# Moving VectorE's small operations to GpSimd and ScalarE, and grouping TensorE's value products by two, in a three-layer attention kernel

## The chip, the cores and the metric

The kernel runs on one core of a Trainium2 chip. TensorE (PE) multiplies matrices, VectorE (DVE) and ScalarE (ACT) read its results, GpSimd (POOL) works on SBUF alone in this kernel, and SyncE (SP) issues DMAs. The metric is device time in microseconds (us), lower is better. The kernel before takes 3939.44 us, the median of 3 runs (3933.48 to 3941.12).

## The reference, cut to what matters

Eight images of 128 channels and 1024 tokens go through three layers. Each is a normalisation, a projection to q, k and v for 8 heads of 16 channels, an attention, an output projection and a residual sum:

```python
x = conv(x)                      # group norm; softmax(q k^T / 4) v; (x + proj) / sqrt(2)
t = tokens(x)
t = t + attn(layer_norm(t))      # causal mask; softmax(q k^T / 4) v; proj + b
n = layer_norm(t)
n = n + conv3(n) + pos_b         # depthwise, 3 taps along the tokens
q, k, v = split(n @ W + b)
logits = q k^T / sqrt(128)
idx = top_k(logits, 16)          # of the 1024 keys of each query
t = t + softmax(logits[idx]) v[idx] @ Wo + b
```

The three are called conv, attn and ffn below. Each has 64 heads (8 images of 8), so there are 192 heads in all.

## The kernel before

All 192 heads run one after another in the order of the list `ORDER`: 15 conv, 8 attn, 11 conv, then six groups "ffn, attn, attn, conv", then groups "ffn, attn, conv" until the conv heads run out, then "ffn, attn", and at last ffn heads alone. A head has 8 slots, one for each tile of 128 keys. The engines have no queue of their own to choose from: five lists (`TENSOR_ORDER`, `SCALAR_ORDER`, `VECTOR_ORDER`, `POOL_ORDER`, `SYNC_ORDER`) give every job a nominal time in slots, and each engine runs its jobs in the order of these times, waiting on semaphores as they come. So a job that waits holds up everything behind it on its engine.

A head's scores are made twice. First by queries (`score_tile`, line 942): TensorE fills one of two PSUM buffers of 128 queries by 1024 keys, and VectorE finds the row's maximum. For conv and attn that is one pass (`tile_max`, L818, shorter for attn's triangle). For ffn it is the selection of the 16 largest: four passes per tile, called a, b, c and d (L822 the 8 largest, L829 remove them, L833 the next 8, L837 remove them), and ScalarE turns what was removed into a mask (L688). The maxima are negated and split into two bf16 parts (`negate`, L849 and L851), TensorE turns them into two rows (`max_rows`, L951), and ScalarE copies the rows beside the queries (L693).

Then the scores are made by keys (`score_block`, L968): blocks of 128 keys by 512 queries go into the two halves of one PSUM buffer, an ffn block gets its mask by four more products (L974), ScalarE takes the exponential (L683) into a ring of four tiles, and TensorE makes the value products (`values`, L987): for each key tile four products of 17 columns of v, side by side in `o_acc`. The 17th column is the sum. The values of slot s come at nominal time s + 2.8, `LAG` = 2 slots behind their block.

At a head's end ScalarE copies `o_acc` (L700), TensorE transposes it (`turn`, L994), ScalarE copies it into `rows` (L706), VectorE inverts the sums (`invert`, L856), and GpSimd multiplies (`normalise`, L619).

After a layer's last head of an image comes an epilogue: transposes of the mix (L1001, L713), projection (L1007), and the residual sum into `stream` (`residual`: ScalarE for conv, L719, VectorE for attn and ffn, L869). Before a layer's first head of an image comes a prologue: group norm, or a layer norm (L1015 to L640, with `variance_out` on VectorE, L896), for ffn the 3-tap convolution (`convolve_own` on ScalarE, L746, `convolve_others` on VectorE, L900 and L902), the q, k and v projections (L1048, L1053, L1060), v copied out with its bias (`v_out`: VectorE for conv and ffn, L909), and q and k split into three bf16 parts by ScalarE and GpSimd in turn (L777 to L658) and stored by DMA. All small results of TensorE share one PSUM bank, `side`; TensorE waits until it is emptied before it fills it again.

VectorE's passes between two ffn heads are spread over the slots by a table of weights: `slot_weight` says how long a slot of each kind is taken to be, `pass_cost` how long a pass is. The fill of a score tile stands 1.3 slots ahead of its pass.

## Time and profile before

| | before |
|---|---|
| median of 3 runs | 3939.44 us |
| the profiled execution | 3936.23 us |
| its span, first to last instruction | 3934.4 us |
| VectorE busy | 3512.2 us, 89% |
| TensorE busy | 3230.3 us, 82% |
| ScalarE busy | 2511.0 us, 64% |
| GpSimd busy | 388.5 us, 10% |
| chain that ended last: VectorE, TensorE, issue, ScalarE | 52%, 30%, 10%, 8% |

Some 2 us lie around the span. The busy shares are means over stages: in the page's 40 slices VectorE goes from 4 to 8 tenths in the first eighth up to 9 later, while TensorE is at 9 in the first eighth and at 7 at the end. A busy time is the union of an engine's records; VectorE's records overlap a little, so its passes come closer together than they are long.

### The profile page before, as it was taken

How to read it: one execution, taken by the hardware profiler on the slowest of the kernel's cores; microseconds unless marked ns; L12 is line 12 of the kernel's file. 1: busy time of each engine (PE TensorE's matmuls, PEld its weight loads, DVE VectorE, ACT ScalarE, POOL GpSimd, SP SyncE). 2: the span in 40 equal slices, each digit the busy share in tenths (PEclk: the TensorE clock that was granted, in tenths of full speed). 3: DMA queues.
4: the chain of work that ended last, by engine and by line, in shares of the span. 5: the costliest groups of instructions: out<-in, count | busy, mean ns of one | idle time of the engine just before them, and what ended most of it. 6: DMA issues, size and time to landing. Idle time of an engine off the chain costs nothing.

```text
span 3934.4 us, 67265 instructions
## 1 busy us (share of the span) xinstructions
PE 3230.3 (82%) x26256; PEld 1366.9 (35%) x26256; DVE 3512.2 (89%) x4853; ACT 2511.0 (64%) x4289; POOL 388.5 (10%) x365
## 2 busy tenths in 40 slices
PE   6999988888988888888888888888787877777777
PEld 2334333333333333333333333333333333333323
DVE  4756588888999999999989999999999999999996
ACT  4786767566766767666676666666665655554444
POOL 1020212001110101110010100101010100010000
PEclk9999999999999999999999999999998889886767
DMA  2220212001020101101011100101001100001000
GB/s 92 82 99 26 89 57 85 25 25 49 21 94 17 57 25 47 61 21 57 17 58 57 49 25 21 63 17 57 25 29 46 47 19 22 17 17 33 22 1 6
DMA packets 76443, 165.17 MB, mean 42 GB/s; under 512 B 8928, under 2 KB 9312, under 8 KB 76128
## 3 DMA queue, kind: packets, MB, share of 16 engines
q1 hardware_dynamic: 75264, 159.42, 12.1%
q8 instruction: 210, 3.44, 0.4%
q10 hardware_dynamic: 864, 1.45, 0.1%
q14 instruction: 105, 0.86, 0.1%
HBM read 81.14 MB, written 79.69 MB: 41 GB/s over the span
## 4 chain that ended last, share of the span: by engine, by line
DVE 52%; PE 30%; issue 10%; ACT 8%; DMA 0%; POOL 0%; ACTq 0%; SPq 0%; DVEq 0%; POOLq 0%
DVE picked L829 12%; DVE picked L837 10%; DVE rowmax L818 10%; DVE best L822 9%; DVE next_best L833 8%; PE score L942 7%; PE o_acc L987 6%; PE score_t L968 6%; ACT p_exp L683 3%; ACT unpicked L688 2%; PE side L1053 1%; PE side L1048 1%; ACT qstack L693 1%; PE side L1007 1%; PE score_t L974 1%
## 5 line engine op out<-in xcount | busy, mean ns | idle before, releaser
L683 ACT ACTIVATE p_exp<-score_t 128x512 f32<-128x512 f32 (+3 forms) x2816 | 1516.8, 568 | 793.8 <-PE score_t L974 534.1
L942 PE MATMUL score<-kstack,qstack 96*128 96x512 bf16 (+3 forms) x2816 | 890.3, 392 | 536.9 <-DVE picked L829 277.8
L968 PE MATMUL score_t<-qstack,kstack 98*128 98x512 bf16 (+3 forms) x2816 | 1069.3, 395 | 99.1 <-ACT p_exp L683 86.2
L818 DVE TENSOR_REDUCE rowmax<-score 128x1 f32<-128x1024 f32 (+7 forms) x1024 | 994.0, 977 | 172.4 <-PE score L942 99.8
L987 PE MATMUL o_acc<-p_exp,v 128*17 128x256 f32 (+4 forms) x12288 | 930.6, 377 | 0.0
L688 ACT ACTIVATE unpicked<-picked 128x1024 bf16<-128x1024 f32 x512 | 539.7, 1054 | 155.7 <-DVE picked L837 154.6
L822 DVE MAX8 best<-score 128x8 f32<-128x1024 f32 x512 | 625.1, 1221 | 3.0 <-PE score L942 2.7
L833 DVE MAX8 next_best<-picked 128x8 f32<-128x1024 f32 x512 | 622.2, 1215 | 0.0
L829 DVE MATCH_REPLACE8 picked<-best,score 128x1024 f32<-128x1024 f32 x512 | 621.3, 1213 | 0.0
L837 DVE MATCH_REPLACE8 picked<-next_best,picked 128x1024 f32<-128x1024 f32 x512 | 618.5, 1208 | 0.0
L942 PEld LDWEIGHTS score<-kstack,qstack 96*128 96x128 bf16 x2816 | 211.4, 101 | 887.3 <-DVE picked L829 362.3
L968 PEld LDWEIGHTS score_t<-qstack,kstack 98*128 98x128 bf16 x2816 | 284.9, 102 | 609.2 <-ACT p_exp L683 295.6
L974 PE MATMUL score_t<-cb,unpicked 128*128 128x128 bf16 x4096 | 436.5, 234 | 0.0
L974 PEld LDWEIGHTS score_t<-cb,unpicked 128*128 128x128 bf16 x4096 | 348.4, 105 | 220.0 <-issue 79.7
L987 PEld LDWEIGHTS o_acc<-p_exp,v 128*17 128x17 f32 x12288 | 208.0, 97 | 442.5 <-issue 320.0
L619 POOL TENSOR_TENSOR mix<-rows,inv_sum 128x128 f32<-128x128 f32 x192 | 82.6, 430 | 2770.8 <-DVE inv_sum L856 2632.1
L693 ACT ACTIVATE qstack<-side 2x1024 bf16<-2x1024 bf16 x192 | 195.1, 1016 | 149.8 <-PE side L951 146.7
L856 DVE RECIPROCAL inv_sum<-rows 128x8 f32<-128x8 f32 x192 | 37.7, 196 | 116.4 <-ACT rows L706 116.1
L951 PE MATMUL side<-cb,negmax 128*2 128x128 bf16 x1536 | 128.5, 232 | 3.2 <-ACT kf L758 2.5
L951 PEld LDWEIGHTS side<-cb,negmax 128*2 128x2 bf16 x1536 | 103.8, 90 | 47.3 <-issue 10.0
L945 PE MATMUL score<-cb 128*128 128x128 bf16 x512 | 117.9, 230 | 0.0
L971 PE MATMUL score_t<-cb 128*128 128x128 bf16 x512 | 117.8, 230 | 0.0
(88 smaller groups left out, 1795.8 us busy)
## 6 DMA issues: line engine op xcount, KB each, us to landing
qstack<-q_rows SPq DMA_DIRECT2D x192, 192.0 KB, 2.7
kstack<-k_rows SPq DMA_DIRECT2D x192, 192.0 KB, 3.1
q_rows<-qparts SPq DMA_DIRECT2D x24, 768.0 KB, 3.5
k_rows<-kparts SPq DMA_DIRECT2D x24, 768.0 KB, 3.3
q_rows<-qparts SPq DMA_DIRECT2D x24, 512.0 KB, 4.5
k_rows<-kparts SPq DMA_DIRECT2D x24, 512.0 KB, 4.2
q_rows<-qparts SPq DMA_DIRECT2D x24, 256.0 KB, 4.8
k_rows<-kparts SPq DMA_DIRECT2D x24, 256.0 KB, 4.7
```

Of the source, the lines that this page charges most:

```text
L683: nc.scalar.activation(p_exp[:, s % RING, half * HALF + lo:(half + 1) * HALF], score_t[:, u % 2, lo:HALF], ACT.Exp, scale=SCALE[b.kind]).t ...
L688: nc.scalar.activation(unpicked[:, b.rank % 2, u, :], picked[:, u % 2, :], ACT.Relu, bias=1.0, scale=1e-38)\
L693: nc.scalar.activation(qstack[ROWS:ROWS_M, b.g % STACKS, :], side_rows[ROWS:ROWS_M, :], ACT.Copy)\
L818: nc.vector.reduce_max(rowmax[:, b.rank % 2, u:u + 1], flat[BUFFER[b.g, u][0]][:, 0:w], AX_X).then_inc(x_used, 1)
L822: nc.vector.max(best[:, b.rank % 2, u, :], flat[BUFFER[b.g, u][0]]).then_inc(first_best, 1)
L829: nc.vector.match_replace(picked[:, u % 2, :], best[:, b.rank % 2, u, :], flat[BUFFER[b.g, u][0]], REMOVED).then_inc(f_used, 1)
L833: nc.vector.max(next_best[:, u % 2, :], picked[:, u % 2, :]).then_inc(second_best, 1)
L837: nc.vector.match_replace(picked[:, u % 2, :], next_best[:, u % 2, :], picked[:, u % 2, :], REMOVED)\
L942: ins = nc.tensor.matmul(dst[:, half, 0:w], q, kstack[0:ROWS, to, half * HALF:half * HALF + w], start=True, stop=not masked)
L968: ins = nc.tensor.matmul(dst[:, lo:HALF], k, qstack[0:ROWS_M, to, half * HALF + lo:(half + 1) * HALF], start=True, stop=not (diagonal or b ...
L974: ins = nc.tensor.matmul(dst[:, i * P:(i + 1) * P], unpicked[:, b.rank % 2, 4 * half + i, j * P:(j + 1) * P], mask_ident, start=False, sto ...
L987: ins = nc.tensor.matmul(o_acc[c * RUN:c * RUN + D + 1, first * RUN:OW], v[:, b.n, b.image % 2, j, b.head, :], p_runs[:, s % RING, first:T ...
```

## The change

The jobs of VectorE other than passes and the group norm's statistics are given to other engines.

- `negate` goes to GpSimd and becomes three operations: the product by -1 into `neg_top`, a cast to bf16, and the subtraction. `rowmax` gets four buffers instead of two.
- `invert` goes to GpSimd as a power of -1, ahead of `normalise`.
- `residual` of attn and ffn goes to ScalarE, which writes the projection with its bias into `mix_t`; a new GpSimd job `residual_added` adds it to `stream`.
- `variance_out` goes to ScalarE as a copy; GpSimd adds the epsilon (`variance_eps`).
- `convolve_others`: ScalarE makes the two scaled and shifted copies behind `convolve_own`, GpSimd adds them.
- `v_out` is on ScalarE for all layers. The bias of v is no longer added there: two small products at the start carry it through the projection weights into the projection's bias. The bias table `vbias` and its DMA go.
- `values` of slots s and s + 1 (s even) stand together at the nominal time of the later one.
- The tables: `ORDER` begins with 14 conv, 8 attn, 12 conv; the slot weights go from conv 1.55, attn 1.25, ffn 2.45 to 1.8, 1.4, 2.2; a negation costs nothing in the plan; the epilogue begins one slot later, and the ffn prologue has one slot more behind the convolution.

```diff
-ORDER = ["conv"] * 15 + ["attn"] * 8 + ["conv"] * 11 + ["ffn", "attn", "attn", "conv"] * 6 + ...
+ORDER = ["conv"] * 14 + ["attn"] * 8 + ["conv"] * 12 + ['ffn', 'attn', 'attn', 'conv'] * 6 + ...
...
-    return 0.35 + {"conv": 1.2, "attn": 0.9, "ffn": 2.1}[HEAD[g].kind]
+    return 0.6 + {"conv": 1.2, "attn": 0.8, "ffn": 1.6}[HEAD[g].kind]
...
-    return 0.35 if name == "negate" else 1.3
+    return 0.001 if name == "negate" else 1.3
...
-    + [(s + LAG + 0.8, "values", HEAD[s // TILES], s % TILES, 0) for s in range(TILES * N)]
+    + [((s | 1) + LAG + 0.8 + 0.01 * (s % 2), "values", HEAD[s // TILES], s % TILES, 0) for s in range(TILES * N)]
...
+POOL_ORDER = by_slot(
+    [(turn_step(b.g) + READ + 0.05, "invert", b, 0, 0) for b in HEAD]
+    + [(turn_step(b.g) + READ + 0.1, "normalise", b, 0, 0) for b in HEAD]
+    + [(begin, name, b, u, 0) for begin, _, b, name, u in PASSES if name == "negate"]
+    + STEPS["pool"])
...
+            def invert(b, _):
+                pool.wait_ge(rows_ready, b.g + 1)
+                nc.gpsimd.tensor_tensor(inv_sum[:, b.g % 2, :], rows[:, b.g % 2, :, D], neg_one[:], ALU.pow).then_inc(inv_ready, 1)
+
+            def residual_added(c, half):
+                pool.wait_ge(residual_out, 2 * c.added + half + 1)
+                x = stream[:, c.image, columns(half)]
+                nc.gpsimd.tensor_tensor(x, x, mix_t[:, columns(half)], ALU.add).then_inc(stream_ready, 1)
+
+            def convolve_others(c, _):
+                pool.wait_ge(own_made, 3 * c.image + 2)
+                nc.gpsimd.tensor_tensor(mixed[:, 1:T], mixed[:, 1:T], squared[:, 1:T], ALU.add).then_inc(convolved, 1)
+                pool.wait_ge(own_made, 3 * c.image + 3)
+                pool.wait_ge(convolved, 2 * c.image + 1)
+                nc.gpsimd.tensor_tensor(mixed[:, 0:T - 1], mixed[:, 0:T - 1], centred[:, 0:T - 1], ALU.add).then_inc(convolved, 1)
+
+            def negate(b, _):
+                if b.kind == "ffn":
+                    pool.wait_ge(first_best, TILES * (b.rank + 1))
+                    top = best[:, b.rank % 2, :, 0]
+                else:
+                    pool.wait_ge(x_used, TILES * (b.rank + 1))
+                    top = rowmax[:, b.rank % 4, :]
+                n = NEGATED[b.g]
+                if n:
+                    pool.wait_ge(negmax_ready, n)
+                nc.gpsimd.tensor_scalar(neg_top[:], top, -1.0, None, ALU.mult).then_inc(neg, 1)
+                if b.g >= 4:
+                    pool.wait_ge(maxrow_ready, b.g - 3)
+                pool.wait_ge(neg, 2 * n + 1)
+                nc.gpsimd.tensor_copy(negmax[:, b.g % 4, :, 0], neg_top[:]).then_inc(neg, 1)
+                pool.wait_ge(neg, 2 * n + 2)
+                nc.gpsimd.tensor_tensor(negmax[:, b.g % 4, :, 1], neg_top[:], negmax[:, b.g % 4, :, 0], ALU.subtract)\
+                    .then_inc(negmax_ready, 1)
...
             def residual(c, half):
                 act.wait_ge(proj_ready, c.half(half))
-                nc.scalar.activation(stream[:, c.image, columns(half)], side[:], ACT.Identity, bias=conv_pb[:], scale=2.0 ** -0.5)\
-                    .then_inc(stream_ready, 1)
+                if c.kind == "conv":
+                    nc.scalar.activation(stream[:, c.image, columns(half)], side[:], ACT.Identity, bias=proj_b[:, 0:1],
+                                         scale=2.0 ** -0.5).then_inc(stream_ready, 1)
+                else:
+                    nc.scalar.activation(mix_t[:, columns(half)], side[:], ACT.Identity, bias=proj_b[:, c.n:c.n + 1])\
+                        .then_inc(residual_out, 1)
...
+            def variance_out(c, _):
+                act.wait_ge(var_ready, c.norm + 1)
+                nc.scalar.activation(rstd_t[:, 0, :], side[:, 0:2 * TILES:2], ACT.Copy).then_inc(var_read, 1)
...
+                nc.scalar.activation(squared[:, 1:T], normed[:, 0:T - 1], ACT.Copy, scale=col("pos_w0")).then_inc(own_made, 1)
+                nc.scalar.activation(centred[:, 0:T - 1], normed[:, 1:T], ACT.Copy, scale=col("pos_w2")).then_inc(own_made, 1)
...
-            def negate(b, _):
...
-                nc.vector.tensor_scalar(negmax[:, b.g % 4, :, 0], top, -1.0, None, ALU.mult).then_inc(neg, 1)
-                dve.wait_ge(neg, NEGATED[b.g] + 1)
-                nc.vector.scalar_tensor_tensor(negmax[:, b.g % 4, :, 1], top, -1.0, negmax[:, b.g % 4, :, 0], ALU.mult, ALU.subtract)\
-                    .then_inc(negmax_ready, 1)
-
-            def invert(b, _):
-                dve.wait_ge(rows_ready, b.g + 1)
-                nc.vector.reciprocal(inv_sum[:, b.g % 2, :], rows[:, b.g % 2, :, D]).then_inc(inv_ready, 1)
...
```

The first place where the order moves is VectorE at the end of an ffn head's selection in the middle of the program. `picked` is the tile being worked on, `best` and `next_best` the two sets of eight, `rowmax` a conv or attn head's maxima. Before:

```order
L829 MATCH_REPLACE picked<-best,score 128x1024
L818 TENSOR_REDUCE rowmax<-score 128x1
L856 RECIPROCAL inv_sum<-rows 128x8
L849 TENSOR_SCALAR negmax<-rowmax 128x8
L851 SCALAR_TENSOR_TENSOR negmax<-rowmax,negmax 128x8
L837 MATCH_REPLACE picked<-next_best,picked 128x1024
L833 MAX next_best<-picked 128x8
L849 TENSOR_SCALAR negmax<-best 128x8
L851 SCALAR_TENSOR_TENSOR negmax<-best,negmax 128x8
L837 MATCH_REPLACE picked<-next_best,picked 128x1024
```

The same place now:

```order
L890 MATCH_REPLACE picked<-best,score 128x1024
L879 TENSOR_REDUCE rowmax<-score 128x1
L898 MATCH_REPLACE picked<-next_best,picked 128x1024
L894 MAX next_best<-picked 128x8
L898 MATCH_REPLACE picked<-next_best,picked 128x1024
L883 MAX best<-score 128x8
```

The five small operations are gone and the passes stand in the same order.

The second is TensorE in the second conv head, where `score` is a tile by queries, `score_t` a block by keys, and `o_acc` the value products. Before:

```order
L942 MATMUL score<-kstack,qstack 128x512 x2
L968 MATMUL score_t<-qstack,kstack 128x512 x2
L987 MATMUL o_acc<-p_exp,v 17x256 x4
L942 MATMUL score<-kstack,qstack 128x512 x2
L968 MATMUL score_t<-qstack,kstack 128x512 x2
L987 MATMUL o_acc<-p_exp,v 17x256 x4
```

The same place now:

```order
L962 MATMUL score<-kstack,qstack 128x512 x2
L988 MATMUL score_t<-qstack,kstack 128x512 x2
L962 MATMUL score<-kstack,qstack 128x512 x2
L988 MATMUL score_t<-qstack,kstack 128x512 x2
L1007 MATMUL o_acc<-p_exp,v 17x256 x8
```

The value products stand eight in a row behind two slots' blocks, four in a row behind one slot's before.

The third is GpSimd in the prologue of the second image's conv layer, where `qparts` and `kparts` are the bf16 parts, `mix` the normalised heads and `small` the group norm. Before:

```order
L629 TENSOR_TENSOR small<-small,neg_half 128x1
L619 TENSOR_TENSOR mix<-rows,inv_sum 128x8x16
L645 TENSOR_TENSOR centred<-squared,qparts 128x1024
L649 TENSOR_TENSOR qparts<-centred,qparts 128x1024
L619 TENSOR_TENSOR mix<-rows,inv_sum 128x8x16
L654 TENSOR_TENSOR centred<-kf,kparts 128x1024
L658 TENSOR_TENSOR kparts<-centred,kparts 128x1024
```

The same place now, from the first normalised head on:

```order
L635 TENSOR_TENSOR inv_sum<-rows,neg_one 128x8
L629 TENSOR_TENSOR mix<-rows,inv_sum 128x8x16
L659 TENSOR_SCALAR neg_top<-rowmax 128x8
L663 CAST negmax<-neg_top 128x8
L665 TENSOR_TENSOR negmax<-neg_top,negmax 128x8
L694 TENSOR_TENSOR centred<-squared,qparts 128x1024
L698 TENSOR_TENSOR qparts<-centred,qparts 128x1024
L635 TENSOR_TENSOR inv_sum<-rows,neg_one 128x8
L629 TENSOR_TENSOR mix<-rows,inv_sum 128x8x16
L703 TENSOR_TENSOR centred<-kf,kparts 128x1024
L659 TENSOR_SCALAR neg_top<-rowmax 128x8
L663 CAST negmax<-neg_top 128x8
```

Each head puts four more operations into GpSimd's row, and some of them stand between the long ones of a prologue.

## Rows read from the trace of the kernel before

**Rows 1.** Stretches of the run: length, busy us (count) per engine, TensorE's granted clock, DMA.

```profile
0.00:500.00 500.00, 449.46 (x3490) 172.97 (x3490) 306.52 (x402) 343.52 (x615) 81.36 (x73) 0.99 0.24 78
500.00:1200.00 700.00, 597.52 (x4924) 249.05 (x4920) 606.64 (x853) 462.34 (x813) 88.13 (x77) 0.93 0.15 50
1200.00:2870.00 1670.00, 1396.04 (x11903) 590.97 (x11902) 1586.36 (x2194) 1120.14 (x1933) 158.73 (x153) 0.96 0.12 40
2870.00:3420.00 550.00, 418.63 (x3554) 191.57 (x3554) 533.66 (x759) 330.03 (x551) 39.66 (x40) 0.89 0.10 32
3420.00:3900.00 480.00, 344.84 (x2179) 151.17 (x2175) 473.86 (x640) 238.16 (x352) 19.79 (x21) 0.70 0.05 15
```

**Rows 2.** VectorE's groups of 500:3900: busy us, mean ns, idle before, releasers.

```profile
L818 DVE TENSOR_REDUCE rowmax<-score 128x1 f32<-128x1024 f32 (+7 forms) x776 | 728.7, 940 | 83.2 <-PE score L945 50.5 <-PE score L942 31.8
...
L856 DVE RECIPROCAL inv_sum<-rows 128x8 f32<-128x8 f32 x161 | 31.4, 195 | 43.8 <-ACT rows L706 43.5
L849 DVE TENSOR_SCALAR negmax<-rowmax 128x8 bf16<-128x8 f32 x97 | 22.4, 230 | 2.0
L869 DVE SCALAR_TENSOR_TENSOR stream<-side,cols,stream 128x512 f32<-128x512 f32 x28 | 20.9, 748 | 14.9 <-PE side L1007 14.8
L909 DVE TENSOR_TENSOR v<-side,vbias 128x512 f32<-128x512 f32 x22 | 15.1, 687 | 15.1 <-PE side L1060 14.5
...
L902 DVE SCALAR_TENSOR_TENSOR rows_t<-normed,cols,rows_t 128x1023 f32<-128x1023 f32 x7 | 9.1, 1301 | 0.2
...
L896 DVE TENSOR_SCALAR rstd_t<-side 128x8 f32<-128x8 f32 x13 | 2.2, 166 | 14.4 <-PE side L1021 14.2
```

**Rows 3.** VectorE in order of time: start us, us, line, operation.

```profile
3307.25 1.20 DVE L818 TENSOR_REDUCE rowmax<-score 128x1 f32<-128x1024 f32 x1
3308.48 0.17 DVE L849 TENSOR_SCALAR negmax<-rowmax 128x8 bf16<-128x8 f32 x1
...
3308.78 1.22 DVE L833 MAX8 next_best<-picked 128x8 f32<-128x1024 f32 x1
3309.91 0.07 DVE L829 MATCH_VALUE_LOAD picked<-best,score 128x8 f32 x1
...
3311.11 0.19 DVE L856 RECIPROCAL inv_sum<-rows 128x8 f32<-128x8 f32 x1
3311.21 0.04 DVE L837 MATCH_VALUE_LOAD picked<-next_best,picked 128x8 f32 x1
```

**Rows 4.** TensorE in order of time, in a conv head and at the run's end.

```profile
150.00 0.38 PE L968 MATMUL score_t<-qstack,kstack 98*128 98x512 bf16 x1
150.31 0.63 PE L987 MATMUL o_acc<-p_exp,v 128*17 128x256 f32 x8
150.87 0.39 PE L968 MATMUL score_t<-qstack,kstack 98*128 98x512 bf16 x1
151.09 0.38 PE L942 MATMUL score<-kstack,qstack 96*128 96x512 bf16 x1
...
3919.22 1.49 PE L987 MATMUL o_acc<-p_exp,v 128*17 128x256 f32 x24
```

**Rows 5.** GpSimd's groups over the whole run.

```profile
L619 POOL TENSOR_TENSOR mix<-rows,inv_sum 128x128 f32<-128x128 f32 x192 | 82.6, 430 | 2770.8 <-DVE inv_sum L856 2632.1 <-ACT rows L706 110.1 <-issue 28.5
...
L640 POOL TENSOR_TENSOR normed<-normed,centred 128x512 f32<-128x512 f32 x32 | 40.7, 1271 | 139.7 <-ACT normed L742 139.7
...
L625 POOL TENSOR_TENSOR rstd_t<-rstd_t,neg_half 128x8 f32<-128x8 f32 x16 | 26.2, 1639 | 49.7 <-DVE rstd_t L896 49.7
```

**Rows 6.** All engines in an early attn head, in order of time.

```profile
303.53 0.28 ACT L706 ACTIVATE rows<-side 128x136 f32<-128x136 f32 x1 [0.33 <-PE side L994]
...
303.85 0.20 DVE L856 RECIPROCAL inv_sum<-rows 128x8 f32<-128x8 f32 x1 [1.71 <-ACT rows L706]
...
307.25 0.17 DVE L851 SCALAR_TENSOR_TENSOR negmax<-rowmax,negmax 128x8 bf16<-128x8 f32 x1
...
307.58 0.61 PE L951 MATMUL side<-cb,negmax 128*2 128x128 bf16 x8
```

126 lines of the change are left out of this document (54 added, 72 removed).

## The prediction

> **What bounds the kernel now.** I read the busy shares by stretch first, since the kernel changes its mix of heads as it goes. In the first 500 us TensorE is busy 449 us and VectorE 307: TensorE is the bound there. From 500 to 1200 us VectorE has 607 of 700 and TensorE 598, so neither holds the other all the time. From 1200 us on VectorE leads: 1586 of 1670, 534 of 550, 474 of 480, while TensorE has 1396, 419 and 345 [rows 1]. The chain of waits, which is made of VectorE for half of the run, says the same. So second I read VectorE's own groups between 500 and 3900 us, for what its time is made of besides the passes. There are short operations that other engines could do, and idle time ahead of them: 43.8 us ahead of the inversion, 14.9 ahead of the residual sum, 15.1 ahead of v, 14.4 ahead of the variance, 2.0 ahead of the negations of maxima, 90 us together. Ahead of the maxima there are 83.2 us, in which VectorE waits for a score tile of TensorE [rows 2]. Third I read the order in time for what a short operation really takes away from the passes, because VectorE's records overlap: a pass has a record of 1.22 us, but the next instruction starts 1.13 us behind its start (3308.78 to 3309.91) [rows 3].
>
> **Part 1, VectorE's operations that leave.** All of it is counted between 500 and 3900 us; before that VectorE is not the bound. A negation: the maximum before it starts at 3307.25 and the next pass at 3308.78, which is 1.53 us, 0.40 more than a pass [rows 3]. One negation belongs to each head, and 161 inversions say how many heads there are in this stretch [rows 2]: 161 x 0.40 = 64 us. An inversion takes 0.10 us (3311.11 to 3311.21): 16 us. The residual sum is 20.9 us busy, v 15.1, the variance 2.2, and the convolution twice 9.1 = 18.2, since its other half is a like operation [rows 2]. These 56 us are records; 77 of them at 0.08 us of overlap each make it 50. Together 130 us. VectorE is at 87 to 99% of its time in these stretches and takes its jobs in order, so I count all of it; nothing of VectorE lay beside it.
>
> **Part 2, the waits that leave with them.** VectorE stood idle for 90 us because one of these jobs had come to the head of its row before TensorE or ScalarE had its input ready. Those engines now wait among themselves, and VectorE goes on with a pass. Lower bound 0: the engine that was late for the inversion is late for the next tile too. Upper bound 90. I take 50, nearer to the upper end, since from 1200 us on TensorE is busy only 84% and can catch up [rows 1].
>
> **Part 3, the tile waits.** The 83 us ahead of the maxima [rows 2] depend on where TensorE's fills stand among the slots. The new weights put more passes into conv and attn slots and fewer into ffn slots, and the pairs give TensorE time. But the pairs also hold the fills up: alone, the value products hold TensorE 0.56 us (150.31 to 150.87), and two in a row about 1.0 us; two score buffers give a fill about one pass, 1.13 us, before VectorE misses it. Bounds: all but 13 us of the 83 go (70), or a third comes on top (-25). I take 25, most of it between 500 and 1200 us, where TensorE and VectorE are about as busy.
>
> **Part 4, the pairs, in the first 500 us.** The switch costs show in the trace: a value product starts 0.31 us behind the block before it where a like product starts 0.22 us behind (150.00 to 150.31, 150.87 to 151.09), and the next block starts 0.56 us behind it. At the end of the run three tiles' products stand in a row, 24 records in 1.49 us, where one tile's 8 take 0.63: each further one costs 0.43 us [rows 4]. So a pair saves 0.09 + 0.56 - 0.43 = 0.22 us. A head has four pairs, and (192 - 161 = 31 heads, less the last one or two) some 28 heads lie before 500 us: 112 x 0.22 = 25 us at most. But ScalarE is busy 344 of these 500 us [rows 1], gets more to do, and takes its exponentials from two half buffers only, so that TensorE with two slots' blocks in a row runs into it. At least 0; I take 12. From 1200 us on a pair is worth nothing by itself, since VectorE is what TensorE waits for.
>
> The Trainium skill (TensorE: Matmul & The Clock Gate, Part 3, on what overlaps) says that a weight load overlaps a running product only where their row groups differ. The value products all use the same rows, so by that rule the second of a pair would pay its loads of about 0.1 us again, and the pairs would bring about half. The trace's 0.43 us for each further tile [rows 4] leaves no room for that, so I go by the row.
>
> **Part 5, what is added.** GpSimd is busy 388 us (10%). A power of 128x8 takes 1.64 us (the one in the trace is the layer norm's); a small product lies below the 0.43 us of the normalisation, and a 512 wide sum takes 1.27 us like the rescale [rows 5]. Per head 1.64 + 3 x 0.43 = 2.93 us at most: 563 us for 192 heads, and about 41 us for 32 residual halves and 41 us for the convolutions. GpSimd comes to at most 1030 us, some 28% of the run: it is no bound in throughput, and what it costs is delay. ScalarE gets the residual sums, v, the variances and the convolutions' copies, some 70 us over the run on top of its 69% in the first stretch and 67% between 1200 and 2870 us [rows 1].
>
> The Trainium skill (GPSIMD Engine Reference, section 3, Performance versus the Vector engine) keeps elementwise work on VectorE as its rule, since GpSimd takes about twice as long. By that rule the move loses; here the row shows even more, 1.64 us against VectorE's 0.20 for 128x8, but on an engine with 90% of its time free, so the rule decides only if the delay reaches TensorE, the third rival below.
>
> Delays that I count: the ffn convolution. VectorE's two operations of 1.30 us become two on GpSimd (at most 2 x 2.5 us) behind two more on ScalarE (like VectorE's, 2.6 us), some 5 us later. The plan gives one more slot; a head takes 3400 / 161 = 21 us, a slot 2.6 us. So 2.5 us of TensorE's wait are left, 8 times, 20 us at most, 0 at least if its fills are ahead; I take 10. At the very end nothing hides: the inversion takes 1.4 us longer, and the residual sum goes through two engines (0.7 and 1.3 us for 0.75), with handovers 4 us.
>
> **The sum.** 130 + 50 + 25 + 12 - 10 - 4 = 203 us. The profiled execution took 3936.23 us, which gives 3733; the median of the runs is 3.2 us higher, so I say **3736 us**. In the best case 130 + 90 + 70 + 25 - 4 = 311 us, 3628; in the worst of this mechanism 130 + 0 - 25 + 0 - 20 - 4 = 81 us, 3858.
>
> **Rivals.**
> *The waits come back as tile waits, about 3830.* TensorE or ScalarE is then the true second bound: parts 2, 3 and 4 bring nothing, and 130 - 10 - 4 = 116 us remain; with the pairs holding fills up by a few tenths more, 3820 to 3860. For it: TensorE is at 84 to 85% between 500 and 2870 us [rows 1], and its order is fixed, so each wait pushes all behind it. Against it: the tile waits are only 83 us of 3400.
> *VectorE runs nearly without a gap, about 3650.* Parts 2, 3 and 4 bring 90, 60 and 25 us, 291 us in all. For it: TensorE and ScalarE are both under 85% from 1200 us on. Against it: prologues are bursts, and their waits don't vanish.
> *Slower, about 3965: TensorE waits for the negated maxima.* `max_rows` needs all three operations of GpSimd, and behind it in TensorE's row stand that head's blocks and the next fills. Three operations at 0.43 and three handovers of 0.10 (the 1.23 us behind the maximum less 1.13) are 1.6 us for 0.40: 1.2 us per head, 230 us in 192 heads if nothing hides it, more if a power or a long operation of a prologue stands in front. From 203 / 192 = 1.06 us per head on the change loses. For it: in an early attn head the rows of negated maxima start 0.33 us behind the start of VectorE's last operation, so there was no slack [rows 6]. Against it: in the same head VectorE had first waited 1.71 us for the inversion's input, with three maxima behind it; that wait goes, and the negation can begin that much earlier. The sum of 303.53 + 0.28 + 0.1 + 1.64 + 0.1 + 0.43 + 0.1 + 1.6 = 307.8 stands against the 307.58 at which TensorE began, so it is close to even there, and there are only some 8 such heads.
> *The change doesn't do what it says.* The order shows that it does; I give it nothing.
>
> **How the numbers follow.** The forecast with its own range of 3690 to 3790 gets 0.57, the returning waits 0.20, the gapless VectorE 0.14, the late maxima 0.07, and 0.02 is left for no change by chance of several. The range of 3650 to 3860 leaves out part of the gapless case and the slow one. A difference of under 0.2% (8 us) can't be told from none here. Faster 0.91, same 0.02, slower 0.07.
>
> **What would show each step.** Parts 1 and 2: in the profile of after, VectorE has only passes and the group norm, starts one 1.13 us behind another, and is busy over 95% from 1200 us on; its waits are for score tiles and masks alone. Part 3: the idle time ahead of the maxima between 500 and 3900 us is about 60 plus 40 us that came back of part 2. Part 4: pairs of 16 records at about 1.06 us, and the first 500 us of work shorter by 12. Part 5: GpSimd busy 700 to 1030 us, TensorE waiting for its `negmax` by less than 20 us in all, for the convolved tokens by about 10. The prediction is wrong if VectorE's share stays below 92% from 1200 us on, if the first stretch gets longer, or if TensorE waits for GpSimd by 100 us or more.

## The result, and the profile after

The changed kernel takes 3851.38 us (median of 4 runs, 3845.66 to 3853.74), the kernel before 3938.95 in the same session: a ratio of 0.9778, 95% interval 0.9761 to 0.9795. It is faster by 88 us, where 203 were forecast (3736). The time lies in the wide range of 3650 to 3860, but not in the 3690 to 3790 that the forecast gave its own mechanism, and the size is wrong by more than half.

The stretches of the run after, which answer to [rows 1] (length, then busy us and count of TensorE, its weight loads, VectorE, ScalarE, GpSimd, then TensorE's granted clock and DMA; this run ends at 3848, inside the last stretch):

```profile
0.00:500.00 500.00, 441.42 (x3501) 185.70 (x3502) 286.58 (x296) 350.38 (x636) 159.33 (x204) 0.99 0.23 77
500.00:1200.00 700.00, 584.95 (x5011) 265.28 (x5010) 592.96 (x739) 474.68 (x839) 182.05 (x236) 0.93 0.15 50
1200.00:2870.00 1670.00, 1395.71 (x12216) 644.88 (x12218) 1565.38 (x1949) 1163.47 (x2025) 406.05 (x547) 0.94 0.12 40
2870.00:3420.00 550.00, 415.83 (x3534) 201.16 (x3526) 543.01 (x707) 341.40 (x566) 106.44 (x143) 0.86 0.09 30
3420.00:3900.00 480.00, 286.76 (x2011) 132.35 (x2008) 387.07 (x495) 216.25 (x323) 52.19 (x69) 0.76 0.05 16
```

The sum is made from VectorE. Behind 500 us it was busy 3512.2 - 306.5 = 3205.7 us of 3434.4 before, and 3375.0 - 286.6 = 3088.4 of 3348.4 after. Its work fell by 117 us, but its idle time rose from 228.7 to 260.0: 117 - 31 = 86 us, the whole difference of the spans. VectorE's groups of 500:3900 after, answering to [rows 2], say what it waits for now:

```profile
L879 DVE TENSOR_REDUCE rowmax<-score 128x1 f32<-128x1024 f32 (+7 forms) x775 | 729.1, 942 | 131.8 <-PE score L962 71.2 <-PE score L965 60.1
L883 DVE MAX8 best<-score 128x8 f32<-128x1024 f32 x512 | 625.8, 1222 | 46.5 <-PE score L962 46.2
...
L890 DVE MATCH_VALUE_LOAD picked<-best,score 128x8 f32 x512 | 38.6, 75 | 41.3 <-ACT unpicked L736 40.0
```

The 90 us ahead of the jobs that left are gone. In their place the score tiles (83.2 and 3.0 before, 131.8 and 46.5 now) and ScalarE's masks (16.9 before, 41.3 now) cost 117 us more. The end of each head (ScalarE's copy of the accumulator, L748) shows where: the first ffn head ends 5 us earlier than before, the last conv head 56, the last attn head 78, the last head 90. Over the 119 heads from the first ffn head to the last conv head the gain grew by 51 us, 0.43 us a head, and over the last 38 heads by 33, 0.88 us a head. Part 1 of the forecast alone is 130 / 161 = 0.81 us a head, so the middle of the run is where the gain fell short. The passes themselves are no longer than before (the maxima 942 ns against 940, the first selection 1222 against 1221), so nothing shows that GpSimd's work beside them slows them.

### The profile page after: what moved, and what is told of

Its sections match the earlier page's. It is cut to its first block and busy times, and to the rows that moved or that the text cites. A ratio compares the mean times of both kernels' runs of the same rounds, so it can differ in the third digit from the quotient of the medians.

```text
span 3848.4 us, 67730 instructions
## 1 busy us (share of the span) xinstructions
PE 3124.7 (81%) x26260; PEld 1429.4 (37%) x26260; DVE 3375.0 (88%) x4183; ACT 2546.2 (66%) x4385; POOL 906.1 (24%) x1198
## 3 DMA queue, kind: packets, MB, share of 16 engines
q10 hardware_dynamic: 720, 1.25, 0.1%
## 5 line engine op out<-in xcount | busy, mean ns | idle before, releaser
L962 PE MATMUL score<-kstack,qstack 96*128 96x512 bf16 (+3 forms) x2816 | 896.8, 396 | 514.6 <-DVE picked L890 276.3
L1007 PE MATMUL o_acc<-p_exp,v 128*17 128x256 f32 (+4 forms) x12288 | 802.2, 384 | 0.0
L635 POOL TENSOR_TENSOR inv_sum<-rows,neg_one 128x8 f32<-128x8 f32 x192 | 318.4, 1658 | 1604.5 <-ACT rows L754 1604.5
L883 DVE MAX8 best<-score 128x8 f32<-128x1024 f32 x512 | 625.8, 1222 | 46.5 <-PE score L962 46.2
L962 PEld LDWEIGHTS score<-kstack,qstack 96*128 96x128 bf16 x2816 | 215.5, 101 | 861.6 <-DVE picked L890 357.9
L1007 PEld LDWEIGHTS o_acc<-p_exp,v 128*17 128x17 f32 x12288 | 290.0, 102 | 376.3 <-issue 209.6
L971 PE MATMUL side<-cb,negmax 128*2 128x128 bf16 x1536 | 123.7, 226 | 42.3 <-POOL negmax L665 28.3
L659 POOL TENSOR_SCALAR neg_top<-rowmax 128x8 f32<-128x8 f32 x128 | 30.8, 241 | 527.4 <-DVE rowmax L879 526.7
L971 PEld LDWEIGHTS side<-cb,negmax 128*2 128x2 bf16 x1536 | 86.6, 86 | 102.3 <-issue 66.1
L748 ACT ACTIVATE head_out<-o_acc 128x256 f32<-128x256 f32 x192 | 74.1, 386 | 76.0 <-PE o_acc L1007 75.8
```

Source lines behind the costliest of these rows:

```text
L635: nc.gpsimd.tensor_tensor(inv_sum[:, b.g % 2, :], rows[:, b.g % 2, :, D], neg_one[:], ALU.pow).then_inc(inv_ready, 1)
L883: nc.vector.max(best[:, b.rank % 2, u, :], flat[BUFFER[b.g, u][0]]).then_inc(first_best, 1)
L962: ins = nc.tensor.matmul(dst[:, half, 0:w], q, kstack[0:ROWS, to, half * HALF:half * HALF + w], start=True, stop=not masked)
L1007: ins = nc.tensor.matmul(o_acc[c * RUN:c * RUN + D + 1, first * RUN:OW], v[:, b.n, b.image % 2, j, b.head, :], p_runs[:, s % RING, first:T ...
```

## The experiments

Times are medians; intervals are those of the ratio to the kernel before, which ran beside each. "After" means the changed kernel, 3851.

**The convolution.** In an ffn prologue of the changed kernel all engines show the same delay. First GpSimd, then ScalarE, then VectorE, each in order of time (start us, us, line, operation, idle before it and what ended that):

```profile
1276.64 1.67 POOL L635 TENSOR_TENSOR inv_sum<-rows,neg_one 128x8 f32<-128x8 f32 x1 [5.61 <-ACT rows L754]
1278.45 0.40 POOL L629 TENSOR_TENSOR mix<-rows,inv_sum 128x128 f32<-128x128 f32 x1
1278.81 2.35 POOL L644 TENSOR_TENSOR rows_t<-rows_t,squared 128x1023 f32<-128x1023 f32 x1
1281.31 2.34 POOL L647 TENSOR_TENSOR rows_t<-rows_t,centred 128x1023 f32<-128x1023 f32 x1
```

```profile
1272.15 1.23 ACT L802 ACTIVATE rows_t<-normed,cols,own_w 128x1024 f32<-128x1024 f32 x1
1273.28 1.13 ACT L803 ACTIVATE squared<-normed,cols 128x1023 f32<-128x1023 f32 x1
1274.32 1.13 ACT L804 ACTIVATE centred<-normed,cols 128x1023 f32<-128x1023 f32 x1
1275.36 1.04 ACT L736 ACTIVATE unpicked<-picked 128x1024 bf16<-128x1024 f32 x1
...
1285.93 0.69 ACT L818 ACTIVATE squared<-side,cols 128x512 f32<-128x512 f32 x1 [7.62 <-PE side L1068]
```

```profile
1276.50 0.09 DVE L890 MATCH_VALUE_LOAD picked<-best,score 128x8 f32 x1 [2.63 <-ACT unpicked L736]
...
1287.94 0.09 DVE L890 MATCH_VALUE_LOAD picked<-best,score 128x8 f32 x1 [5.00 <-ACT unpicked L736]
```

ScalarE's three copies stand in one piece ahead of a mask, and VectorE misses that mask by 2.6 us. GpSimd waits in its own order for a head's `rows`, inverts, normalises, and only then adds; the second addition ends at 1283.65. TensorE's projection waits for it, ScalarE stands 7.6 us behind the projection, the next mask is behind ScalarE, and VectorE waits 5.0 us. TensorE's row in it:

```profile
1283.79 2.04 PE L1068 MATMUL side<-rows_t,wqkv 128*128 128x512 f32 x2 [2.85 <-POOL rows_t L647]
```

Theory A: this is where the middle of the run loses its gain. Theory B: the loss is TensorE's bursts of projections, and the convolution is only near. The first run gave the outer taps back to VectorE:

```diff
-    "ffn": ... ("pool", "convolve_others", None, 1.5)
+    "ffn": ... ("dve", "convolve_others", None, 1.5)
```

> The changed kernel with one part undone: the two outer taps of the ffn images' convolution are made by VectorE again, in its two multiply-adds, and no longer by two ScalarE copies and two GpSimd additions. Theory A (the outer taps are the late step: in the profile after, GpSimd ends them 9 us after ScalarE's first copy, TensorE then waits 2.9 us for them, ScalarE 7.6 us behind it and VectorE 5.0 and 2.6 us behind that): the ffn images lose some 8 us each, VectorE takes back about 3 us of operations each, and the time falls by 30 to 50 us, to 3800 to 3820. Theory B (the waits that came back are bursts of TensorE, where the epilogue of one image meets the prologue of the next; the convolution only happens to stand in one of them): the work returned to VectorE costs 8 x 3 us, the time rises to 3860 to 3880. If the time moves by under 8 us, both lose half.

Measured: 3844.25 (0.9733 to 0.9779), 7 us less than after, with intervals that overlap; neither theory's number. VectorE's busy time to 3900 us rose from 3375.00 to 3394.01, so that 19 us went back into operations; with the 7 us some 26 us of waits are gone. The second run kept the taps where the change had put them, and started earlier (it also has unpaired products, so its base is the unpaired kernel below, 3824):

```diff
-    "ffn": ... (None, None, 2, (("act", "convolve_own", None, 0.9), ("pool", "convolve_others", None, 1.5))),
-                         (None, None, 2, ())) ...
+    "ffn": ... (None, None, 2, (("act", "convolve_own", None, 0.9), ("act", "tap_0", None, 1.9), ("act", "tap_2", None, 2.9),
+                                          ("pool", "add_0", None, 2.5), ("pool", "add_2", None, 3.5))),
+                         (None, None, 4, ())) ...
```

> The changed kernel with the value products unpaired (3824 by itself) and the convolution kept on ScalarE and GpSimd, but laid out over more slots: ScalarE's three copies a slot apart, GpSimd's two additions in slots of their own, and the projection behind them two slots later (but for the last image, which has no room). Theory A (the lateness of the outer taps is what the ffn images lose, and it can be hidden by starting earlier without giving VectorE the work back): faster than 3824 by 15 to 35 us, 3790 to 3810, with VectorE's waits for masks from 1200 to 2800 (37 us) down to under 15. Theory B (the loss is TensorE's burst of projections, wherever it stands): within 8 us of 3824, with the waits for masks still over 25 us.

Measured: 3790.28 (0.9599 to 0.9648), 34 us less than its base. VectorE's waits from 1200 to 2800, first of the base, then of this kernel (us in total, times, longest):

```profile
DVE picked L890 <- ACT unpicked L736: 36.7, 16, 5.4
```

```profile
DVE picked L897 <- ACT unpicked L739: 10.3, 12, 1.1
```

Theory A holds in size and in place: 26 of the 34 us are these waits for masks. So the late convolution cost some 34 us, and it need not go back to VectorE. The edit does two things at once, as it sets the copies and additions apart and starts the projections two slots later; no run tells which of the two paid.

**The inversion and the negation.** If the waits that left with a job are truly gone, giving the job back must bring them back in full.

```diff
-    (turn_step(b.g) + READ + 0.05, "invert", b, 0, 0)  in GpSimd's list, pow(rows, -1)
+    (turn_step(b.g) + READ + 0.05, "invert", b, 0, 0)  in VectorE's list, reciprocal(rows)
```

> The changed kernel with one part undone: the 161 inversions are VectorE's reciprocals again; all else as changed. The changed kernel takes 3851. As the prediction had it (the inversion's own time, 16 us, and the 43.8 us that VectorE stood waiting ahead of it leave with it, and no other wait takes their place): slower by 50 to 65 us, 3901 to 3916. Rival (those waits were TensorE's and ScalarE's lateness at a head's turn, and VectorE stands as long for the same lateness at the next score tile): slower by 10 to 25 us, 3861 to 3876, and with the inversion back the waits for tiles and masks, 218 us from 0 to 3800 less the first 500, are smaller by 20 us or more.

Measured: 3887.98 (0.9851 to 0.9891), 37 us more than after, between the two. VectorE's waits from 500 to 3330 us of the changed kernel:

```profile
DVE rowmax L879 <- PE score L962: 71.2, 55, 4.7
DVE rowmax L879 <- PE score L965: 60.1, 64, 5.3
DVE best L883 <- PE score L962: 46.2, 29, 4.3
DVE picked L890 <- ACT unpicked L736: 36.6, 20, 5.0
```

The same with the inversion back on VectorE:

```profile
DVE inv_sum L899 <- ACT rows L750: 75.9, 67, 4.3
DVE rowmax L875 <- PE score L962: 66.3, 58, 3.6
DVE rowmax L875 <- PE score L965: 41.4, 50, 3.4
DVE best L879 <- PE score L962: 36.9, 35, 2.8
DVE picked L886 <- ACT unpicked L732: 12.0, 12, 1.9
DVE small L920 <- PE side L1054: 1.7, 3, 0.6
```

VectorE waits 75.9 us ahead of the inversion, and for everything else 158.3 instead of 214.1. So of 76 us of waits at this job, 56 are only moved from another place, and 20 are its own. With its 16 us of operations that is the 37 measured. The rival had the mechanism, though the operations and the net waits together came to more than it allowed.

The negation, all of it back on VectorE, and then for the first 30 heads alone (on the spread kernel, 3790):

```diff
-    [... if name != "negate"]                                   # VectorE's list
+    [... if name != "negate" or NEGATED[b.g] < EARLY]           # EARLY = all heads, or 30
```

> The changed kernel with one part undone: the 161 pairs of negations are VectorE's again; all else as changed. As the prediction had it (64 us of VectorE's time, all but those of the first heads on the path, and 2 us of waits): slower by 50 to 66 us, 3901 to 3917. Rival (the negation on GpSimd costs TensorE 28 us of waits for the negated maxima, some of them on the path, and VectorE waits for the tiles behind them): slower by 25 to 45 us only, with the first attn heads at 10.0 us again, not 10.3.

> The kernel with unpaired products and the convolution spread (3790), with the negations of the first 30 heads on VectorE and all later ones on GpSimd. Theory A (in the first 500 us TensorE waits for the negated maxima, and GpSimd's three small operations take longer than VectorE's two: the kernel with all negations on VectorE ended that stretch 9 us earlier): faster by 7 to 11 us, 3779 to 3783. Theory B (those 9 us come from something else, or are given back behind the first stretch): within 3 us of 3790.

Measured: 3901.16 (0.9882 to 0.9924), 50 more than after, the lower edge of what the prediction asks for and 5 above the rival; but the first ffn head ends at 615.7 us instead of 624.6, so that behind it the negation costs 59. VectorE's busy time behind 500 us rises by 57 (3088.4 to 3145.5), so nearly all of the 59 are operations. For the first heads alone: 3777.23 (0.959 to 0.9623), 13 less than the spread kernel by the medians, 7 by the ratios, whose intervals overlap; in the profiled runs the 34th head ends 12.5 us earlier. TensorE in the first attn heads, after, which answers to [rows 6]:

```profile
310.01 0.61 PE L971 MATMUL side<-cb,negmax 128*2 128x128 bf16 x8 [0.70 <-POOL negmax L665]
...
320.29 0.61 PE L971 MATMUL side<-cb,negmax 128*2 128x128 bf16 x8 [0.70 <-POOL negmax L665]
```

The same in the kernel of the last run below, where VectorE negates for these heads:

```profile
303.49 0.61 PE L996 MATMUL side<-cb,negmax 128*2 128x128 bf16 x8 [0.16 <-DVE negmax L923]
313.23 0.61 PE L996 MATMUL side<-cb,negmax 128*2 128x128 bf16 x8 [0.16 <-DVE negmax L923]
```

TensorE waits 0.70 us for GpSimd's three operations and 0.16 for VectorE's two, and a head takes 10.28 us against 9.74: the whole difference is the wait.

**The weights.** The old weights under the new kernel, and a further step in the same direction (against the spread kernel):

```diff
-    return 0.6 + {"conv": 1.2, "attn": 0.8, "ffn": 1.6}[HEAD[g].kind]
+    return 0.35 + {"conv": 1.2, "attn": 0.9, "ffn": 2.1}[HEAD[g].kind]   # a_old_weights
+    return 0.85 + {"conv": 1.2, "attn": 0.7, "ffn": 1.1}[HEAD[g].kind]   # c_unp_spread_w
```

> The changed kernel with the planner's old weights of a head's slots (0.35 more than 1.2, 0.9 and 2.1 for the three kinds, in place of 0.6 more than 1.2, 0.8 and 1.6), so that the maximum passes are dealt out as before. Theory A (the dealing of the passes is not where the time went): within 10 us of the changed kernel. Theory B (the new weights put too few passes beside some heads, and the tile waits in the middle come from that): faster by 15 us or more. Theory C (the new weights are part of the gain): slower by 15 us or more.

> As the kernel with unpaired products and the convolution spread, and with the planner's weights moved on by the same step as the change moved them (0.85 more than 1.2, 0.7 and 1.1), so that the maximum passes are dealt out more evenly over the slots. The old weights cost 31 us against the new. Theory A (more room beside conv heads is what helps, and the optimum is not reached): faster than its twin by 5 to 20 us. Theory B (the new weights are at the optimum): slower than its twin by 5 to 30 us.

Measured: 3882.54 (0.9843 to 0.9874), 31 more than after, which is theory C: a third of the whole gain hangs on these numbers. The further step: 3799.19 (0.9623 to 0.9668), 9 more than its twin by the medians, with intervals that overlap; it gains nothing.

**The pairs.** Alone on the kernel before, and taken out of the changed kernel:

```diff
-    + [((s | 1) + LAG + 0.8 + 0.01 * (s % 2), "values", ...)]
+    + [(s + LAG + 0.8, "values", ...)]
```

> The kernel before with one part of the change alone: the value products of two key tiles in one block. As the prediction had it (0.22 us for each pair in the first 500 us, nothing later): faster by 12 us. As the first stretch of the changed kernel suggests, which came out 4.7 us shorter, not 12: faster by 3 to 6 us. If pairs hold up the fills of score tiles: slower by 5 us or more.

> The changed kernel with the value products of each key tile in a block of their own again, as before the change; all else as changed. Theory A (pairs save TensorE time where TensorE sets the end, in the first 500 us and nowhere else): slower by 5 to 12 us, all of it before 500 us. Theory B (a block of 16 products holds up the fill of the next score tile, and that is where the tile waits of VectorE between 500 and 2870 us come from): faster by 15 to 40 us, with the tile waits of that stretch (130 us) down by as much. Theory C (TensorE's time counts in the middle as well): slower by more than 20 us.

Measured: pairs alone 3923.03 (0.995 to 0.9976), 15 less than before; the changed kernel without pairs 3823.88 (0.9695 to 0.973), 27 less than with them. The same edit gains on the one and loses on the other. And not in the first 500 us: there the first ffn head ends 1.6 us earlier with pairs on the kernel before, and 1.2 earlier on the changed one. The loss builds up from 660 to some 2400 us, though TensorE is less busy with pairs (3124.7 us against 3203.9). It stands in VectorE's waits for score tiles. From the end of the 34th head to that of the 156th (2256 us with pairs, 2225 without, 31 more), first with pairs, then without:

```profile
DVE rowmax L879 <- PE score L962: 60.7, 45, 4.7
DVE rowmax L879 <- PE score L965: 50.0, 51, 5.3
DVE best L883 <- PE score L962: 44.5, 27, 4.3
```

```profile
DVE rowmax L879 <- PE score L962: 53.9, 43, 3.3
DVE rowmax L879 <- PE score L965: 46.6, 47, 5.6
DVE best L883 <- PE score L962: 25.4, 21, 3.3
```

These are 155 us against 126, 29 of the 31, as theory B expected, while the waits for masks are alike (36 and 37). On the kernel before, pairs raise the waits for tiles too, from 69 to 84 us between the same heads, but VectorE's waits ahead of the inversion fall from 41 to 22 and those for masks from 11 to 3. The changed kernel has no inversion on VectorE that could gain in this way. That this is why the sign differs is my reading, not tested.

Why do pairs hold up the tiles? A first theory was ScalarE's wait at a head's end, tested by leaving the last pair of each head apart; a second, that the early pairs' gain hid behind the negation.

```diff
-    (s | 1) + 0.01 * (s % 2)
+    (s | 1) + 0.01 * (s % 2) if s % TILES < TILES - 2 else s        # p_last
+    (s | 1) + 0.01 * (s % 2) if s < 176 else s                      # d_early_pairs
```

> The changed kernel (3851) with the value products of the last two key tiles of each head apart again, in blocks of their own, and all other pairs kept. Without any pair it is 3824. Theory A (a pair at a head's end holds up ScalarE, which waits for the finished accumulator before it goes on: 62 us of such waits in the trace after from 500 to 3300, 17 us without pairs; the exponentials behind it are late, and with them everything): most of the 27 us come back, 3825 to 3835. Theory B (every block of sixteen products holds up a score tile behind it, wherever in the head it stands): a quarter of it comes back, 3841 to 3849.

> As the kernel with VectorE's negations for the first 30 heads, and the value products in pairs in the first 22 heads alone. Theory A (the prediction's 12 us of the pairs in the first 500 us are there, but were hidden behind the negation on GpSimd, which set the pace of the first heads): faster than its twin by 5 to 12 us. Theory B (a pair saves TensorE nothing that counts, since the first heads go by the chain from maxima over the negation to the exponentials): within 3 us of its twin.

Measured: 3856.76 (0.978 to 0.9832) without the last pairs, no gain: theory A falls, and B's small gain isn't there either. Pairs in the first 22 heads: 3773.88 (0.9579 to 0.962), 3.4 less than the twin, just outside B's 3 and short of A's 5, with intervals that overlap: no difference that counts. In the profiled runs the 22nd head ends 6.2 us earlier with them, the 34th 3.5, and the last head 3.4 later. The third theory was the meeting of a pair with a projection in one slot; three runs with projections set apart, all pairs in place:

```diff
+    wide = 2 <= chain.image <= 6 and name in ("project_q", "project_k", "project_v")   # gap + 1: e_wide_pairs
...
+    while at in taken or apart and at % 4 != 0:     # a slot without a pair: e_even_pairs
...
+    while at in taken or apart and at % 4 != 1:     # a slot with a pair: e_odd_pairs
```

> As the kernel with the projections two slots apart (3769), with all value products in pairs. Pairs cost the changed kernel 27 us. Theory A (a pair costs where a projection stands in the same slot, so that TensorE has too much in that slot and too little in the next): with the projections further apart fewer meet, and the cost falls under 15 us, 3770 to 3783. Theory B (a pair holds up the score tiles of its slot, whatever else stands there): the cost stays over 20 us, 3790 to 3800.

> All value products in pairs, the convolution spread, and the projections of q, k and v of the images 2 to 6 (of conv 4 to 6) four slots apart, in slots of the kind that has no pair. Theory A (pairs cost where they meet a projection): 3760 to 3775, and its twin, whose projections stand as far apart but in the slots of the pairs, is slower by 10 to 25 us. Theory B (the pair itself): both within 6 us of each other.

> The twin: all value products in pairs, the convolution spread, the same projections four slots apart, but in slots that have a pair. Theory A: slower than its twin by 10 to 25 us. Theory B: within 6 us of it.

Measured: 3801.98 (0.9637 to 0.9676), 33 more than without pairs (3769, below); the twins 3782.98 (0.9585 to 0.9626) and 3788.87 (0.9594 to 0.9639), the same. Whether a projection stands in a slot with a pair doesn't matter, so the third theory falls as well; the distance between projections may, as both lie 13 to 19 us below the kernel with two slots.

A fourth theory is the clock. TensorE in order of time near the same place of the program, with pairs (the changed kernel) and without:

```profile
1186.07 1.03 PE L962 MATMUL score<-kstack,qstack 96*128 96x512 bf16 x2 [1.73 <-DVE rowmax L879]
1186.90 1.06 PE L988 MATMUL score_t<-qstack,kstack 98*128 98x512 bf16 x2
1187.75 1.06 PE L962 MATMUL score<-kstack,qstack 96*128 96x512 bf16 x2
1188.74 1.91 PE L1007 MATMUL o_acc<-p_exp,v 128*17 128x256 f32 x16
1190.59 1.03 PE L962 MATMUL score<-kstack,qstack 96*128 96x512 bf16 x2
```

```profile
1177.62 0.59 PE L962 MATMUL score<-kstack,qstack 96*128 96x512 bf16 x2
1178.15 0.63 PE L1007 MATMUL o_acc<-p_exp,v 128*17 128x256 f32 x8
1178.71 0.60 PE L962 MATMUL score<-kstack,qstack 96*128 96x512 bf16 x2
```

With pairs TensorE has no product for 1.73 us, and what stands behind the gap runs at 1.2 GHz: two score products in 1.03 us, not 0.60, the pair in 1.91 us where it takes 1.06 at 2.4 GHz. VectorE waits 1.57 us for the tile that stands behind that pair. But the place doesn't show that pairs bring the slow clock on. It lasts from 1185.4 to 1192.2 us here, and the kernel without pairs had its own just ahead of the rows shown, from 1162.6 to 1172.8, in which VectorE was busy for 10.17 of 10.20 us all the same.

I counted the score products of 512 columns (L962) from 640 to 2750 us that took over 0.5 us, 0.38 being one at 2.4 GHz: 127 of 1406 with pairs, 101 of 1430 without, 147 of 1400 with all pairs but the last. From the 34th head to the 156th TensorE is at 1.2 GHz for 280 us with pairs and for 259 without. The Trainium skill (TensorE: Matmul & The Clock Gate, Part 1, on the clock gate) says that the clock follows how busy TensorE has been lately; these rows agree, as pairs leave TensorE busy for 1886 of 2256 us there and single products for 1933 of 2225. So two runs make TensorE busier between the pairs, one of them without pairs:

```diff
+    if j % 2 == 0 and n == len(halves(b.kind, j)) - 1:      # the same product once more, overwritten
+        nc.tensor.matmul(dst[:, lo:HALF], k, qstack[...], start=True, stop=True)
```

> The changed kernel (3851), with one product of the scores for the exponentials (512 columns, 0.2 us) made twice in every second slot, the slots that have no pair; the second overwrites the first with the same numbers. Some 160 us of TensorE's time are added. Theory A (pairs cost because they leave TensorE idle for longer in the slots between, and its granted clock falls to 1.2 GHz more often: 127 of the 1406 score products from 640 to 2750 take over 0.5 us, 101 of 1430 without pairs, 73 in the kernel with wide projections): the repeated products keep the clock up, fewer than 100 are slow, and the time stays or falls, 3825 to 3851, in spite of the added work. Theory B (the pair itself holds up score tiles): the added work is only added, slower by 10 to 60 us, with as many slow products as before.

> The same repeated products in the changed kernel with unpaired value products (3824). Theory A: TensorE was busier here already, so that the repeated products help less or not at all, and pairs cost under 12 us between the two kernels with repeated products. Theory B: slower than 3824 by as much as the other, and pairs cost over 20 us still.

Measured: 3855.96 (0.9778 to 0.9828) with pairs, 3860.58 (0.9782 to 0.9836) without. The slow products fall to 63 of 1411 and 56 of 1414, the time at 1.2 GHz between those heads is 171 us in both, and the run times are the same within their intervals. But that is made in the first stretch, where the added work makes TensorE the bound and pairs gain (the 34th head ends 18.5 us earlier with them). From there to the 156th head, pairs cost 2256.2 - 2225.4 = 31 us without the added products and 2250.4 - 2235.3 = 15 with them, between the two theories.

This halving is not shown to be the clock's share. The added products also give TensorE more to do, and what pairs save is worth more then, as the first stretch shows. The 21 us more at 1.2 GHz (280 - 259) are, at half speed, some 10 us of TensorE's work, an estimate from these two numbers. And on the kernel before, pairs bring 55 us more at 1.2 GHz (215 to 270) and the same heads still take 8.6 us less. So pairs cost VectorE's waits for tiles, that is shown; why stays open. The clock may be a part of it, and the pair's length of 1.06 us in front of a score tile is my guess; neither is shown.

**Projections further apart, and all together.** The projections of q, k and v two slots apart in images 2 to 6 (on the spread kernel, 3790), and then with the early negations and early pairs:

```diff
-    at = at if first else at + (2 if gap == 4 and chain.image == 7 else gap)
+    at = at if first else at + (2 if gap == 4 and chain.image == 7 else gap + wide)
```

> The kernel with unpaired products and the convolution spread (3790), with the projections of q, k and v two slots apart, in place of one, in the images 2 to 6 (the first two and the last have no room). Theory A (the waits of VectorE for tiles that are left, 88 us from 500 to 1200 and 51 from 1200 to 2800, come from TensorE's bursts of projections beside the turn of a head): faster by 10 to 30 us. Theory B (a projection costs a score tile the same delay wherever it stands): within 6 us of 3790.

> The parts that paid, together: unpaired value products from the 23rd head on and pairs ahead of it, the convolution spread, the negations of the first 30 heads on VectorE, and the projections two slots apart in the images 2 to 6. If they add up (3790 less 21 for the projections, 13 for the negation and 0 to 3 for the early pairs): 3750 to 3758. If two of them gained the same wait: 3762 to 3772.

Measured: 3769.21 (0.9566 to 0.96), 21 less by the medians and 16 by the ratios: the waits left for tiles were bursts of projections in part; 73 of 1458 score products are slow here. All together: **3755.53** (0.9541, interval 0.9519 to 0.9562), 96 us faster than the changed kernel and 181 faster than before. The parts add up, within the 3750 to 3758 that was expected if they do.

## Why the prediction was right or wrong

- **Part 1, the operations that leave (130 us): right within 13.** VectorE's work behind 500 us fell by 117. Its largest term, 64 us for the negations, came back as 57 us of busy time when undone.
- **Part 2, the waits that leave with them (50): wrong, and this is the first step that failed.** Parts 2, 3, 5 and the run's end were to take 50 + 25 - 10 - 4 = 61 us of idle time from VectorE; it rose by 31. I bounded part 2 from 0 to 90 and chose the middle because TensorE was busy only 84%. A mean share doesn't say whether an engine is late at one place. The inversion shows the rate: 56 of 76 us were lateness of TensorE and ScalarE that VectorE meets at the next score tile or mask, and 20 were gained. The residual sum, v and the variance, 44 of the 90 us, were not given back one by one, so their rate stays open.
- **Part 3, the tile waits (25): nothing came of it in sum.** The weights bring 31 us. The pairs, whose hold on the fills it had named and put into its lower bound of -25, cost 31. An estimate from the runs, as if their differences add up: without the 34 us of the convolution, the 31 of the pairs and the forecast's 4 at the end, the 31 us of added idle time become 38 us less. With 31 of these for the weights, part 2 brought 7 us, or 20 by the inversion's run, where 50 were due.
- **Part 4, the pairs (12 in the first 500 us): wrong in place and sign.** Their cost on TensorE was read rightly, 1.06 us for 16 records, so that the second tile's products cost 0.43 us again and pay no loads. In the first stretch 1 to 2 us came of it. In the middle, where I had them at nothing, they cost 31 us of waits for score tiles; why they hold up the tiles stays open. That TensorE spends more time at 1.2 GHz with pairs was in no term either.
- **Part 5, the convolution (10): mis-sized.** It cost some 34. I counted 2.5 us an image, the delay of the added steps less the slot that the plan gives, and TensorE indeed waits only 13.9 us for them. What I left out is the rest of the chain in one prologue: ScalarE's copies ahead of a mask, GpSimd's inversion ahead of the additions, and ScalarE's row stopped behind the projection, 5.0 us at VectorE for 2.9 at TensorE.
- **The first rival (the waits come back) had the mechanism of part 2, and its 3820 to 3860 holds the time, but in part by luck.** It has pairs that hold up fills, but no gain from the weights, which bring 31, and 10 us for the convolution, which cost 34; these two misses nearly cancel.
- **The late maxima (third rival):** true for the first heads, at 0.54 us in each attn head rather than 1.2, some 12 us at the 34th head; behind the first ffn head VectorE gains 59 us by being rid of the negations. TensorE waits 28.3 us for `negmax` over the run, where I had said under 20.
- **What I said would show it:** VectorE's share from 1200 us on is (1565.4 + 543.0 + 387.1) of 2648.4, 94%, between the 95 of the forecast and the 92 at which I called it wrong. The idle time ahead of the maxima is 131.8 us, not about 100. GpSimd is busy 906 us, inside 700 to 1030.

A power of 128x8 takes 1658 ns on GpSimd where VectorE's inversion took 195 [rows 2], but a 512 wide sum 1274 against 748, and the convolution's 1023 columns 2344 against 1301. The Trainium skill (GPSIMD Engine Reference, section 3, Performance versus the Vector engine) gives about twice VectorE's time for elementwise work; the wide rows roughly agree, at 1.7 and 1.8 times, and the small power is over eight times as long. By that rule the change would have lost; it gained, on a GpSimd that had been 90% idle, but where its delay reached the path (the negations of the first heads, the convolution) undoing or hiding it paid.

GpSimd's groups of 500:3900 after, answering to [rows 5]:

```profile
L635 POOL TENSOR_TENSOR inv_sum<-rows,neg_one 128x8 f32<-128x8 f32 x163 | 270.3, 1658 | 1457.6 <-ACT rows L754 1457.6
...
L640 POOL TENSOR_TENSOR stream<-stream,mix_t 128x512 f32<-128x512 f32 x30 | 38.2, 1274 | 166.5 <-ACT mix_t L771 166.5
L665 POOL TENSOR_TENSOR negmax<-neg_top,negmax 128x8 bf16<-128x8 f32 x161 | 33.7, 209 | 13.9
```

## What to carry to other kernels

When a job leaves the engine that bounds, count its own operations in full, but its waits with care: an engine that was late for that job can be late for the next one too. Here 20 of 76 us at the inversion were gained, about a quarter, and no other job of this kind was measured alone. Price a job that moves to a slower engine by the whole row behind it in its stage, and start it earlier where the plan has slots; that kept the move and gained 34 us here, with the projections two slots later. And try each part of a bundle by itself on both kernels, since the pairs gained 15 us on the one and lost 27 on the other.

## What the runs showed of the hardware that was not expected

With less to do TensorE spent more time at the lower clock. Between the 34th and the 156th head it is at 1.2 GHz for 280 us with pairs and 259 without on the changed kernel, 270 and 215 on the kernel before, 212 and 178 with the projections two slots apart, and in each of the three it is 79 to 81 us less busy with pairs over the run. Products made twice for nothing brought the 280 and the 259 to 171, and the pairs' kernel was no slower for them between these heads (2250 us against 2256). What the lower clock costs a kernel that VectorE bounds is not settled by this: on the kernel before, these heads took 8.6 us less with pairs all the same.
